# Pool waits for the stored rows of the expert tiles in use before it gathers

**Profile.** How to read it: one execution, slowest core, us unless ns; L and a number is a source line. 1 busy time by engine, 2 the same in 40 slices (tenths; PEclk the granted TensorE clock), 3 DMA queues, 4 the chain that set the end, 5 groups by cost and what they waited for, 6 DMA issues and landing times. The chain is left out here.

```text
span 2100.3 us, 32081 instructions
## 1 busy us (share of the span) xinstructions
PE 1741.8 (83%) x11746; PEld 984.9 (47%) x11747; DVE 1309.0 (62%) x2372; ACT 1081.9 (52%) x1887; POOL 648.6 (31%) x733
## 2 busy tenths in 40 slices
PE   4889785999997899588648999999999979168991
PEld 2444353555554466545325545454545436145660
DVE  8787777777774312496356767676767657456224
ACT  4775446777773200364314666666666852255430
POOL 7896102433341000051301424242424422400004
PEclk9999896999999899899779999999999989589996
DMA  4011100011111611030330000000000011678326
GB/s 159 1 41 42 24 13 23 17 34 33 33 33 61 215 47 36 9 111 38 115 124 24 24 1 24 1 24 1 9 1 2 1 61 61 268 266 282 139 99 242
DMA packets 86713, 143.90 MB, mean 69 GB/s; under 512 B 14834, under 2 KB 55282, under 8 KB 86560
## 3 DMA queue, kind: packets, MB, share of 16 engines
q1 hardware_dynamic: 80576, 115.46, 16.5%
q0 software_dynamic: 5984, 26.39, 3.8%
HBM read 91.13 MB, written 50.69 MB: 68 GB/s over the span
## 5 line engine op out<-in xcount | busy, mean ns | idle before, releaser
L1976 POOL TENSOR_TENSOR a_p_lo<-a_work,a_p_hi 128x416 f16<-128x416 f32 (+3 forms) x220 | 216.9, 1010 | 435.7 <-ACT a_p_hi L2042 435.7
L2088 DVE TENSOR_REDUCE a_maxima<-bank 128x1 f32<-128x418 f32 (+3 forms) x360 | 195.7, 585 | 26.9 <-PE bank L2177 24.1
L1169 POOL TENSOR_TENSOR x<-g_work,g_p_hi 128x416 f16<-128x416 f32 (+1 forms) x120 | 122.4, 1042 | 279.4 <-ACT g_p_hi L1163 278.6
L2033 ACT ACTIVATE a_work<-bank 128x416 f32<-128x416 f32 (+2 forms) x360 | 165.9, 513 | 50.0 <-PE bank L2199 49.0
L2042 ACT ACTIVATE a_p_hi<-a_work 128x832 f16<-128x832 f32 (+2 forms) x180 | 161.6, 898 | 5.2
L74 PE MATMUL bank<-g_p_hi,h_hi 128*128 128x416 f16 (+1 forms) x480 | 163.4, 340 | 0.0
L75 PE MATMUL bank<-x,h_hi 128*128 128x416 f16 (+1 forms) x480 | 162.8, 339 | 0.0
L76 PE MATMUL bank<-g_p_hi,h_lo 128*128 128x416 f16 (+1 forms) x480 | 162.8, 339 | 0.0
L257 POOL TENSOR_SCALAR h_hi<-e_iota,e_table 125x128 f16<-125x128 f16 x240 | 155.3, 669 | 10.4 <-PE bank L468 10.4
L2177 PE MATMUL bank<-a_k,a_q 128*128 128x418 f16 (+3 forms) x360 | 110.5, 353 | 54.6 <-DVE a_k L2076 27.2
L2198 PE MATMUL bank<-a_q,a_k 128*128 128x416 f16 (+2 forms) x360 | 124.7, 347 | 8.4 <-DVE a_q L2092 8.4
(11 more groups left out here) (364 smaller groups left out, 4781.9 us busy)
## 6 DMA issues: line engine op xcount, KB each, us to landing
x_w<-in_L_ffn_W SPq DMA_DIRECT2D x48, 384.0 KB, 4.6
slot_rows<-a_stack SPq DMA_DIRECT2D x2, 5184.0 KB, 24.0
x_row<-slot_rows SPq DMA_DIRECT2D x27, 384.0 KB, 3.8
slot_out<-x_y SPq DMA_DIRECT2D x27, 384.0 KB, 2.5
qkv_w<-in_L_ffn_Wqkv SPq DMA_DIRECT2D x18, 384.0 KB, 3.5
p_w<-in_L_gnn_W SPq DMA_DIRECT2D x4, 1536.0 KB, 6.8
w<-in_L_gnn_W SPq DMA_DIRECT2D x16, 384.0 KB, 5.8
p_x_hi<-hidden_hi POOLq DMA_DIRECT2D x4, 1024.0 KB, 8.0
```

The costliest lines, as they stand in the source:

```text
L1169: ins = pool.tensor_tensor(self.lo[:, u % 2, k + i, 0:w], work[:, i, :], self.hi[:, u % 2, k + i, 0:w], ALU.subtract)
L1976: ins = pool.tensor_tensor(p_lo[0:r, n % RING, hd, 0:w], work[0:r, n % RING, hd, 0:w], p_hi[0:r, n % RING, hd, 0:w], ALU.subtract)
L2033: ins = act.activation(work[0:r, n % RING, hd, 0:w], s.ps[2 * (n % 2) + hd][0:r, 0:w], ACT.Exp, scale=scale)
L2088: ins = dve.tensor_reduce(maxima[0:rows(t), hd * NT + t, g:g + 1], bank[0:rows(t), 0:w], AX.X, ALU.max)
```

**Old kernel.**

| | before |
|---|---|
| time, median of 3 runs | 2101.23 us (2101.03 to 2104.15) |
| the profiled execution's own time | 2102.25 us |
| its span | 2100.3 us |
| PE busy | 1741.8 us (83%) |
| DVE busy | 1309.0 us (62%) |
| ACT busy | 1081.9 us (52%) |
| POOL busy | 648.6 us (31%) |
| DMA packets, MB | 86,713, 143.90 |

**Computes.**

```python
x = x + _attention(_layernorm(x, ln1_g, ln1_b), Wqkv, Wproj)
x = x + _moe(_layernorm(x, ln2_g, ln2_b), Wrouter, W1, W2)

def _moe(x, Wrouter, W1, W2):
    ...
    topk_w, topk_idx = jax.lax.top_k(xf @ Wrouter, 2)
    topk_w = jax.nn.softmax(topk_w, axis=-1)
    we = zeros((N, 8)).at[arange(N)[:, None], topk_idx].add(topk_w)
    # for each expert e:
    h = gelu(xf @ W1[e], approximate=False)
    acc = acc + we[:, e][:, None] * (h @ W2[e])
```

**Change tried.** A second tensor in DRAM, `slot_out`, is created earlier, and at the start of attention SP zeroes its rows from tile 20 on (the least number of tiles that 2,500 rows can fill is 20), behind the zeroing of `slot_rows` and ahead of the loads of the attention's weights. Routing writes 16 times the number of tiles in use into one more place of `expert_of`. Pool reads it into a register and waits for that many counts of finished stores, instead of 16 times 27; its wait for the last tile's sums is taken out. All 27 tiles are still computed and stored.

```diff
+LEAST_TILES = -(-TOP * N // P)
...
# attend, sync: behind the zeroing of slot_rows, ahead of load_qkv
+            idle = SLOT_TILES - LEAST_TILES
+            for half in range(2):
+                sp.dma_start(s.slot_out[LEAST_TILES * P:SLOT_TILES * P, half * DHALF:(half + 1) * DHALF]
+                             .rearrange("(i p) d -> p i d", p=P), stack[:, 0:DC, :].rearrange("p c n -> p (c n)")
+                             .bitcast(F32).unsqueeze(1).to_broadcast([P, idle, DHALF])).then_inc(slots_zeroed, 16)
...
# attend, vector: behind the last maximum of the first pair of heads
-                    dve.wait_ge(slots_zeroed, 32)
+                    dve.wait_ge(slots_zeroed, 64)
...
# route, vector
+            dve.tensor_scalar(expert_of[:, SLOT_TILES + 1, 0:1], end[0:1, EXPERTS - 1:EXPERTS], 16.0, None, ALU.mult)
...
# experts, gpsimd
-            pool.wait_ge(y_stored, 16 * SLOT_TILES)
-            pool.wait_ge(down_summed, SLOT_TILES)
+            stored_rows = pool.value_load(expert_of[0:1, SLOT_TILES + 1:SLOT_TILES + 2, 0], min_val=16 * LEAST_TILES,
+                                          max_val=16 * SLOT_TILES)
+            pool.wait_ge(y_stored, stored_rows)
+            pool.nop().then_inc(rows_ready, 1)
+            pool.wait_ge(rows_ready, 1)
             for t in range(NT):
...
# mixture
-    slot_out = nc.dram_tensor("slot_out", (SLOT_TILES * P, D), F32, kind="Internal").ap()
+    slot_out = s.slot_out
...
-        expert_of = sbuf(nc, scope, "expert_of", [1, SLOT_TILES + 1, 2], I32)
+        expert_of = sbuf(nc, scope, "expert_of", [1, SLOT_TILES + 2, 2], I32)
```

More of the change, by code:

```diff
@@ L2738, in experts @@
         combined = sem("combined")
+        rows_ready = sem("rows_ready")
         stored = sem("stored")
@@ L3048, in program @@
         s.x1_dram = nc.dram_tensor("x1_kept", (N, D), F32, kind="Internal").ap()
+        s.slot_out = nc.dram_tensor("slot_out", (SLOT_TILES * P, D), F32, kind="Internal").ap()
         s.slot_rows = nc.dram_tensor("slot_rows", (SLOT_TILES * P, 2 * D), F16, kind="Internal").ap()
```

**Estimate beforehand.** Both touched stages, the tail behind Pool's gathers and the start of attention, were taken to lie on the path that sets the end: 2101.2 - 21 (tail) + 8 (zeroing) = 2088 us, range 2081 to 2094.

**Outcome.** Change in run time: -0.55%.

| | before | after |
|---|---|---|
| time, median of 6 runs each | 2101.75 us (2101.03 to 2107.94) | 2090.05 us (2087.97 to 2094.3) |
| ratio after to before | | 0.9945 (0.9934 to 0.9956) |
| span of the profiled execution | 2100.3 us | 2088.6 us |

The kernel became 0.55% faster, 11.7 us by the medians; the two profiled spans differ by 11.7 us as well.

The account below looks back on a forecast made before the run.

Parts of the forecast that it names:

- The zeroing: Start of attention: another 2.75 MB ahead of the third weight load costs 8 us more, with no slack behind it.
- The floor of the tail: End: VectorE combines only behind its last hidden copy (2054.2); 20 combines, about 20.7 us, end at 2074.9 at best, against 2097.2.
- the tail gives back 20 to 22 us for 23 or 24 tiles used: End: an earlier start of Pool's gathers shortens the tail by 20 to 22 us at the most likely tile counts.
- the spacing of the last tiles: End: last tiles follow 6.86 us apart, so for 24 tiles the gathers may start 20.6 us earlier, near 2040.
- the length of the gathers: End: no length was named for the gathers; only VectorE's last hidden copy was said to limit the gain.
- The 17 us named for 25 tiles: End: if routing fills 25 tiles, seldom expected, the tail gives back some 17 us.
- Only the stores of the last results still meet the gathers: End: the early gathers meet only these stores, since the rows of the last tiles are loaded by then.

**Why the prediction was right, and where a step of it was not.**

The main cause of the measured outcome: Pool's gathers no longer wait for the four tiles that hold no rows, so VectorE combines the results without idle time right behind its last copy for the tiles, and the tail, from the end of that copy to the end of the span, shrank from 46.1 us to 24.05 us. At the start of attention 7.2 us of that are paid back, for the new zeroing. Predicted were 2088 us (2081 to 2094), measured 2090.05 against 2101.75 before.

The zeroing. The prediction said that 2.75 MB written ahead of attention's third weight load, in the same queue, delay it by 8 us at the rate of the old zeroing (11 MB in 33.9 us, which makes 8.5), and that nothing takes this up. That held: ScalarE stood 39.40 us for the load instead of 32.19, 7.2 us more. With the zeroing added and Pool's old wait for all 27 stores kept, the kernel was 8.8 us slower than before (5.9 to 12.0). With the zeroing issued behind that load, ScalarE's wait was 31.21 us and the kernel 8.6 us faster than the change, at 0.9904 of before. The Trainium skill says in "DMA: Bandwidth & Descriptors", section "Queues, rings and completion order", that each DMA engine consumes the descriptors of a ring in ring order. The trace agrees: ScalarE began on the load 41.1 us behind the issue of the first zeroing where 2.75 MB more stood ahead of the load, 33.9 us where they were not written, and 32.9 us where they stood behind it.

The floor of the tail. The prediction said that VectorE cannot combine ahead of its last copy for the tiles, and put 20.7 us of combines behind it, so that the combines end 22 us earlier at best. Measured were 19.9 us of combines without idle time and 4.2 us from there to the end, a gain of 22.07 us in the profile; by ratios, against the kernel that has the zeroing and the old wait, the early start is worth some 20 us.

The step that failed: "the tail gives back 20 to 22 us for 23 or 24 tiles used". Routing fills 23, for which it is right. For 24 it is not: with Pool waiting for a constant 24 tiles the tail was 32.3 us, a gain of 13.8 us on the 46.1 before, and the kernel came to 0.9973 of before instead of 0.9945. Two things were missed.

The first is the spacing of the last tiles. The prediction counted each as 6.86 us, 27.4 us for the four that are not waited for. In the kernel before, the stores of tiles 22 to 26 are issued within this one row, the last one 0.32 us before its end:

```profile
2034.29 24.48 SPq L2756 DMA_DIRECT2D slot_out<-x_y  x5
```

That is 24.2 us for the four. The old start of the gathers was 6.8 us behind the end of VectorE's last copy, so by the prediction's count they would start 20.6 us before that end with 23 tiles and 13.8 us with 24. The changed kernel showed 16.9 us, and with Pool waiting for 24 tiles it was 9.5.

The second is the length of the gathers. The prediction took them to be short enough to hide. With Pool waiting for 24 tiles it was 38.4 us from the first gather to the end of the last combine, and VectorE stood idle for gathered rows, so that the late start came through in the tail in full. With half of the gathers left out, at the same late start, VectorE had no idle time and the tail was 23.2 us. So the length of the gathers binds at 24 tiles, and VectorE's order at 23, where the last gather landed only a few tenths of a us before VectorE came to it.

That the time fell into the range is therefore luck in part: the routing of this input fills 23 tiles. With 24 the kernel would have come to some 2096 us (an estimate: 0.9973 of the 2101.75 before), outside the range that was said to cover 22 to 25 tiles. The 17 us named for 25 tiles is wrong by the prediction's own count: the gathers would start only two tiles, 13.7 us, earlier, and nothing was named that gives back more.

"Only the stores of the last results still meet the gathers" was right as to which transfers meet, but the meeting costs the stores more than was said. In the last 59 us of the changed kernel, which hold three stores ahead of the gathers and four beside them, a tile's store took 5.0 us to land (median), by the view of its DMA issues:

```profile
slot_out<-x_y SPq DMA_DIRECT2D x7, 384.0 KB, 5.0
```

In the kernel before, the like view of the last 70 us has 2.3 us. VectorE's path does not wait for these stores, so the end did not move. The Trainium skill says in "DMA: Bandwidth & Descriptors", section "Issuing engines are not separate DMA queues", that transfers begun by SP and by Pool run on the same 16 engines and interleave. The stores' 2.3 and 5.0 us agree with that.

The remaining 3.2 us of the profile, 1.9 ahead of attention and 1.3 between attention and the tail, lie where the change does nothing or next to nothing, and are no larger than the scatter of executions (before: 2101.03 to 2107.94 us). Whether the change has a part in the 1.3 us was not told apart.

**What to carry to other kernels.**

A wait for work that turns out to be padding can be cut to what the data needs, but the gain ends where the waiting engine's own program order, or the length of what it waits for, takes over. Read both floors from the trace before counting tiles: here 24 us from VectorE's last copy to the end, and 34 to 38 us from the first gather to the end of the last combine. Whatever is written to make the cut possible belongs behind the loads that somebody waits for: here the same 2.75 MB cost 7 to 9 us ahead of a 0.4 MB weight load, and nothing that could be measured behind it (with the zeroing there the kernel gained 20.2 us on the kernel before, and the early start of the gathers is worth some 20 us).

**What was not expected of the hardware.**

Pool's indirect gather took 0.95 us an instruction while VectorE worked on tiles, and about 1.68 us from some 2 us after VectorE had begun its unbroken combines (at 2064.46 in the changed kernel; the gathers from 2066.59 on took 1.67 to 1.70 us). With that the last five of 20 gathers stood 2.0 us apart instead of 1.25. With ten gathers the last one, 2.3 us after the combines began, took 1.58 us. Full DMA engines alone do not slow them. With Pool waiting for 24 tiles these engines were full (1.00) from 2080 to 2090; three gathers that Pool began there while VectorE stood idle (2081.84, 2083.09 and 2084.34) took 0.95 us each, and the next, begun at 2085.59 beside a pair of combines (2085.43 to 2087.50), took 1.68 us. In none of the runs did a gather that ran beside no combine take over 1.0 us, the first one of each run aside; some that did run beside combines took 0.95 us all the same. So the slow ones go with VectorE's combines; in what way the combines slow them was not tried.
